# Three more tiles of each late layer split in high and low: a Compressed Interaction Network on eight cores

## The chip, the cores and the metric

One Trainium2 chip, eight NeuronCores, one program on all of them: the 2048 rows of the batch are dealt out, 256 to a core, and tables and weights go to each core. The metric is the device time of the slowest core, in microseconds (us). Engines: TensorE (PE; its weight loads are PEld), VectorE (DVE), ScalarE (ACT), GpSimd (POOL), and SyncE (SP), which issues most of the DMAs.

## What is computed

For each row of the batch 39 embeddings of 16 floats are looked up. Three layers follow, each on x0 (the 39 fields) and the layer before; 64 of the 128 outputs feed the next layer, the rest is summed over the 16 columns and goes with a dense input into a small MLP:

```python
for idx, (W, b) in enumerate(params):              # W: 39 x fields x 128
    z = jnp.einsum('bhd,bkd,hks->bsd', x0, xk, W) + b[None, :, None]
    z = jax.nn.relu(z)
    if idx != n_layers - 1:
        xk = z[:, :64, :]
        direct.append(z[:, 64:, :])
    else:
        direct.append(z)
z = jnp.sum(jnp.concatenate(direct, axis=1), axis=-1)
h = jnp.concatenate([z, dense_ctx], axis=1)        # 256 + 16 columns
h = relu(h @ W_top1 + b_top1); h = relu(h @ W_top2 + b_top2); y = h @ W_top3
```

All of it is float32.

## The kernel before

A core takes its 256 rows in 16 chunks of 16 rows, so every matmul has 256 columns (16 rows by 16 embedding columns). A layer is a sum over tiles of 128 products x0 * xk: VectorE multiplies the products, TensorE sums them against the weights into PSUM. Layer 0 has 7 tiles in two groups, layers 1 and 2 have 20 tiles each (`TK`), in four groups ("parts") of five (`GT`).

`SPLIT` (L55) says how many of a part's five tiles are split: 4 in part 0, 3 in parts 1 to 3. The rest stays whole (L780). The last tile of part 3 holds 64 rows alone and is stacked: its lower half of `high` is zero, its upper half holds the high part, and two matmuls on `low` (L802, L806) do all of it. The split weights are made at the start from staged loads (`split_weights`, L527, on ScalarE; `low_weights`, L641, on VectorE). `low` of part 0 is VectorE's (`is_dves`, L147), of parts 1 to 3 GpSimd's.

The order is written out by hand (`sequence`, L108): for a chunk c, the four parts of layer 1, then layer 0 of chunk c+1, then layer 2 of chunk c-1; at the end layer 1 of chunk 15, layer 2 of 14 and layer 2 of 15 follow each other with no layer 0 between. Each engine walks this list. TensorE sums a group's whole and high tiles in `sum_main` (L757), and its lows two groups later in `sum_lows` (L791, `LAG`); ahead of layer 2 of chunk 15 it sums all lows that are still owed and then the dense part of the MLP (`mlp_dense`, L810, matmuls at L818). VectorE multiplies group n into one of five product buffers, and waits first until the matmuls and the lows of group n-5 are done (L700 to L706); a low of its own comes behind the next group's product (L744 to L746). ScalarE makes the highs in the order of the groups and evicts the layers with bias and relu (L546, called by `activate0`, `activate1`, `activate2`): the three evictions of layer 1 wait for its last low matmul (L572), and those of layer 0 of the next chunk stand behind them. GpSimd makes its lows in order and issues table lookups in between (L488 to L500) until all 80 are out, during chunk 12. SP's loads of the next chunks wait for products.

Of the kernel before, what the change touches and what calls it, by code (L numbers as in the profile page):

```python
# [14 lines left out]
F32 = mybir.dt.float32  # L15
# [7 lines left out]
P = 128  # L23
# [34 lines left out]
WHOLES = TK - SPLITS  # L58
SPLIT_TILES = [(layer, (part + 1) * GT - SPLIT[part] + at) for layer in (1, 2) for part in range(PARTS) for at in range(SPLIT[part])]
WHOLE_TILES = [(layer, part * GT + at) for layer in (1, 2) for part in range(PARTS) for at in range(GT - SPLIT[part])]  # L60

PRODS = 5
HIGHS = 5
# [79 lines left out]
def is_stacked(part):  # L143
    return part == PARTS - 1
# [19 lines left out]
    return sum(m <= n and is_dves(GROUPS[m]) for m in SUBS)  # L164

def tiles_in(g):
    return len(PARTS0[g.part]) if g.layer == 0 else GT

def split_at(layer, part):

    return (layer - 1) * SPLITS + sum(SPLIT[:part])
# [7 lines left out]
def build(nc, dense_t_in, ids, table, w0_fwd, w0_swp, w12, small, wt1, wt2, out):  # L181
# [5 lines left out]
    with ctx:  # L187
        def sb(name, shape, dt=F32):
            return ctx.enter_context(nc.sbuf_tensor(name, shape, dt))
# [4 lines left out]
        def sem(name):  # L194
            return ctx.enter_context(nc.semaphore(name))
# [4 lines left out]
        w_whole = sb("w_whole", [P, 2 * WHOLES, S])  # L200
        w_high = sb("w_high", [P, 2 * SPLITS, S], F32R)
        w_low = sb("w_low", [P, 2 * SPLITS, S], F32R)
        ids_sb = sb("ids_sb", [P, 2, N_LOOKUPS], I32)
        rows_sb = sb("rows_sb", [P, N_LOOKUPS], I32)
        emb = sb("emb", [P, N_LOOKUPS, D])
# [78 lines left out]
        s_w0sum = sem("w0_summed")  # L284
        s_whigh = sem("w_high_ready")
        s_wlow = sem("w_low_ready")
        s_hzero = sem("lower_halves_zeroed")
        s_gather = [sem(f"looked_up{c}") for c in range(CHUNKS)]
        s_x0 = [sem(f"x0_stored{i}") for i in range(2)]
# [47 lines left out]
        def z_of(layer, c):  # L337
            return (z0, z1, z2[c % 2])[layer][:, 0:W]
# [3 lines left out]
            return prod[0:ROWS0 if g.layer == 0 else P, n % PRODS, 0:tiles_in(g), :]  # L342

        def prod_sub(s):
            return prod[:, SUBS[s] % PRODS, GT - SPLIT[GROUPS[SUBS[s]].part]:GT, :]

        def high_sub(s):
            part = GROUPS[SUBS[s]].part
            first = MAX_SPLIT + 1 - SPLIT[part] if is_stacked(part) else 0
            return high[:, s % HIGHS, first:first + SPLIT[part], :]  # L350

        def low_sub(s):
            return low[:, s % LOWS, 0:SPLIT[GROUPS[SUBS[s]].part], :]

        def piece(i):
            return slice(i * SPLITS, (i + 1) * SPLITS)
# [146 lines left out]
        def _(act):  # L503
# [23 lines left out]
            def split_weights(i):  # L527
                act.wait_ge(s_stage[i], STAGE_LOADS * 16)
                act.activation(w_high[:, piece(i), :], stage[i], ACT.Copy).then_inc(s_whigh, 1)
# [57 lines left out]
            for n, g in enumerate(GROUPS):  # L587
                if g.layer:
                    s = SUB_OF[n]
                    act.wait_ge(s_prod, n + 1)  # L590
                    if s >= HIGHS:

                        act.wait_ge(s_main, SUBS[s - HIGHS] + 1)
                        if pools_until(SUBS[s - HIGHS]):
                            act.wait_ge(s_low, pools_until(SUBS[s - HIGHS]))
                        act.wait_ge(s_dvelow, dves_until(SUBS[s - HIGHS]))
                    both = SPLIT[g.part] - is_stacked(g.part)
                    if is_stacked(g.part):
                        act.activation(high_sub(s)[HALF:P, both, :], prod_sub(s)[HALF:P, both, :], ACT.Copy)  # L599
                    act.activation(high_sub(s)[:, 0:both, :], prod_sub(s)[:, 0:both, :], ACT.Copy).then_inc(s_high, 1)  # L600
                if n == first_of(1, 0):
                    fill(FIRST_FILLS + 4)
                    fill(FIRST_FILLS + 5)
                if n == first_of(1, 0) + 1:
                    fill(FIRST_FILLS + 6)
                if n == last_of(1, 0):
                    split_weights(1)
                for c in range(CHUNKS):
                    if c and n == first_of(0, c) - (3 if c > 3 else 1):
                        copy_x0(c)  # L610
                    if n == min(last_of(0, c) + LAG, first_of(1, c) - 1):
                        activate0(c)
                        if c == 0:

                            for i in range(FIRST_FILLS + 2, FIRST_FILLS + 4):
                                fill(i)
                    if n == min(last_of(1, c) + LAG + 2, first_of(2, c) - 1):
                        activate1(c)
                    if n == min(last_of(2, c) + LAG + 2, len(GROUPS) - 1):
                        activate2(c)  # L620
# [11 lines left out]
        def _(dve):  # L632
# [104 lines left out]
            for n, g in enumerate(GROUPS):  # L737

                mine = n and GROUPS[n - 1].layer and is_dves(GROUPS[n - 1])
                if n == last_of(1, 0) + 1:  # L740
                    lows(n - 1)
                    low_weights(1)
                    mine = False
                multiply(n)  # L744
                if mine:
                    lows(n - 1)  # L746
                if n == last_of(0, 0):
                    low_weights(0)
                for c in range(CHUNKS):
                    if n == min(last_of(1, c) + LAG + 5, len(GROUPS) - 1):  # L750
                        reduce01(c)
                    if n == min(last_of(2, c) + LAG + 5, len(GROUPS) - 1):
                        reduce2(c)

        @block.tensor
        def _(pe):
            def sum_main(n):  # L757
# [9 lines left out]
                if g.layer == 0:  # L767
# [4 lines left out]
                        first = False  # L772
                    mm.then_inc(s_main, 1)
                    return
                many = GT - SPLIT[g.part]
                if g.chunk == 0 and first:
                    pe.wait_ge(s_whole[g.layer - 1], len(QUARTERS) * 16)
                    pe.wait_ge(s_wlow, g.layer)
                for at in range(many):
                    pe.matmul(acc, w_whole[:, whole_at(g.layer, g.part) + at, :],  # L780
                              prod_tiles(n)[:, at, :], start=first, stop=False)
                    first = False
                s = SUB_OF[n]
                pe.wait_ge(s_high, s + 1)
                for at in range(SPLIT[g.part] - is_stacked(g.part)):
                    for w in (w_high, w_low):
                        mm = pe.matmul(acc, w[:, split_at(g.layer, g.part) + at, :], high_sub(s)[:, at, :],  # L787
                                       start=False, stop=False)
                mm.then_inc(s_main, 1)

            def sum_lows(n):  # L791

                g = GROUPS[n]
                if g.layer == 0:
                    return
                s = SUB_OF[n]
                if is_dves(g):
                    pe.wait_ge(s_dvelow, dves_until(n))
                else:
                    pe.wait_ge(s_low, pools_until(n))  # L800
                for at in range(SPLIT[g.part]):
                    mm = pe.matmul(z_of(g.layer, g.chunk), w_high[:, split_at(g.layer, g.part) + at, :],  # L802
                                   low_sub(s)[:, at, :], start=False, stop=False)
                if is_stacked(g.part):

                    mm = pe.matmul(z_of(g.layer, g.chunk), w_low[:, split_at(g.layer, g.part) + at, :],  # L806
                                   low_sub(s)[:, at, :], start=False, stop=True)
                mm.then_inc(s_lowsum, 1)

# [150 lines left out]
```

## Time and profile before

| | |
|---|---|
| median of 3 runs | 346.31 us (343.8 to 362.69) |
| the profiled execution | 345.85 us, of it the slowest core's span 344.1 us |
| spans of the eight cores | 338.5 to 344.1 us |
| TensorE, weight loads | busy 325.9 us (95% of the span), 296.2 us |
| VectorE, ScalarE, GpSimd | busy 279.3, 193.9, 268.4 us |
| lows on GpSimd (L494) | 95 of 128x768, 178.2 us |
| chain that ended last | TensorE 83%, DMA 8%, GpSimd 3% |

The profile follows one execution on its slowest core. Times in its rows are in us from the start of the span; matmuls are pipelined and their ends are modelled. The chain of waits is the work that ended last, followed back from the last instruction and printed in order of time. "x4" is the number of instructions merged into a row. A bracket behind a row of a timeline is the idle time of the engine ahead of it and what ended it.

### The profile page before, as it was taken

The page shows a single profiled execution, that of the slowest core. Times are in us where ns is not written, and L with a number is a line of the kernel's source. Part 1 is how long each engine was busy: PE and PEld are TensorE (multiplying, and loading weights), DVE is VectorE, ACT ScalarE, POOL GpSimd, SP SyncE. Part 2 cuts the span into 40 slices and gives each one's busy share as a digit, 9 for nine tenths or more (in the row PEclk, how much of TensorE's full clock was granted, in tenths as well). Part 3 has the DMA queues.
Part 4 walks back from the last instruction along what each step waited for, and adds up shares of the span by engine and source line. Part 5 has one row for each costly group of instructions (what it writes and reads, how often), then busy time and mean ns, then how long its engine had stood idle before and what let it go on. Part 6 is the DMA issues. An engine that isn't in the chain of part 4 may idle for free.

```text
span 344.1 us, 6053 instructions; the slowest of 8 cores (338.5 to 344.1 us)
## 1 busy us (share of the span) xinstructions
PE 325.9 (95%) x2046; PEld 296.2 (86%) x2046; DVE 279.3 (81%) x243; ACT 193.9 (56%) x316; POOL 268.4 (78%) x183
## 2 busy tenths in 40 slices
PE   8789399799799999999999999999999999999997
PEld 7687289688699999999989898999999999999895
DVE  1378597685898898989898989999899899999740
ACT  5277163445547374838374756657474647474533
POOL 5448589889976999998989999998987656668560
PEclk9899789899899999999999999999999999999999
DMA  5774979999999999999999999999999999630000
GB/s 110 156 161 42 228 168 207 215 212 227 227 238 218 229 159 224 204 228 212 224 198 209 187 205 200 182 194 198 222 210 218 216 217 214 153 106 0 0 2 0
DMA packets 37773, 60.38 MB, mean 175 GB/s; under 512 B 22509, under 2 KB 27289, under 8 KB 37742
## 3 DMA queue, kind: packets, MB, share of 16 engines
q1 hardware_dynamic: 35006, 59.31, 79.9%
q0 software_dynamic: 2560, 0.66, 2.5%
q8 instruction: 16, 0.26, 0.4%
q14 instruction: 15, 0.12, 0.2%
q10 hardware_dynamic: 176, 0.02, 0.0%
HBM read 59.00 MB, written 0.97 MB: 174 GB/s over the span
## 4 chain that ended last, share of the span: by engine, by line
PE 83%; DMA 8%; POOL 3%; issue 3%; SPq 1%; DVE 1%; ACT 0%; POOLq 0%
PE z L770 14%; PE z_xk L780 14%; PE z_xk L787 14%; PE z L780 12%; PE z L787 12%; PE z_xk L802 7%; PE z L802 6%; DMA emb<-in_table_dram,rows_sb 4%; DMA pair<-x_rows 2%; POOL emb L467 2%; POOL low L494 1%; DMA x_rows<-emb 1%; PE z_xk L895 1%; DVE prod L707 1%; DMA ids_sb<-in_ids_dram 1%
## 5 line engine op out<-in xcount | busy, mean ns | idle before, releaser
L494 POOL TENSOR_TENSOR low<-prod,high 128x768 fp32r<-128x768 f32 x95 | 178.2, 1890 | 32.0 <-ACT high L600 30.7
L600 ACT ACTIVATE high<-prod 128x768 fp32r<-128x768 f32 (+2 forms) x128 | 106.1, 844 | 94.0 <-DVE prod L707 90.4
L467 POOL DMA_INDIRECT emb<-in_table_dram,rows_sb x80 | 89.0, 1112 | 30.1 <-issue 12.4
L707 DVE TENSOR_TENSOR prod<-xh,z_xk 128x1280 f32<-128x1280 f32 x64 | 93.4, 1480 | 15.6 <-POOL low L494 10.6
L707 DVE TENSOR_TENSOR prod<-xh,xk 128x1280 f32<-128x1280 f32 x64 | 93.3, 1479 | 11.5 <-issue 4.9
L770 PE MATMUL z<-prod,w_sb 117*128 117x256 f32 (+1 forms) x224 | 57.3, 400 | 7.3 <-DVE prod L707 6.8
L780 PE MATMUL z<-prod,w_whole 128*128 128x256 f32 x224 | 59.7, 383 | 2.1 <-DVE prod L707 1.7
L787 PE MATMUL z<-high,w_high 128*128 128x256 f32 x192 | 60.1, 343 | 1.1 <-ACT high L600 0.7
L787 PE MATMUL z_xk<-high,w_high 128*128 128x256 f32 x192 | 58.9, 337 | 0.0
L780 PE MATMUL z_xk<-prod,w_whole 128*128 128x256 f32 x224 | 58.8, 378 | 0.0
L770 PEld LDWEIGHTS z<-prod,w_sb 117*128 117x128 f32 (+1 forms) x224 | 43.1, 202 | 13.3 <-issue 7.8
L734 DVE TENSOR_TENSOR low<-prod,high 128x1024 fp32r<-128x1024 f32 (+1 forms) x33 | 47.6, 1441 | 2.7 <-ACT high L600 1.1
L787 PE MATMUL z<-high,w_low 128*128 128x256 f32 x192 | 48.5, 282 | 0.0
L787 PE MATMUL z_xk<-high,w_low 128*128 128x256 f32 x192 | 47.7, 279 | 0.0
L780 PEld LDWEIGHTS z<-prod,w_whole 128*128 128x128 f32 x224 | 38.0, 191 | 5.6 <-issue 2.2
L802 PE MATMUL z<-low,w_high 128*128 128x256 f32 x208 | 39.7, 305 | 2.0 <-POOL low L494 1.8
L787 PEld LDWEIGHTS z_xk<-high,w_high 128*128 128x128 f32 x192 | 36.2, 188 | 5.6 <-ACT high L600 4.3
L787 PEld LDWEIGHTS z<-high,w_high 128*128 128x128 f32 x192 | 36.6, 191 | 4.1 <-ACT high L600 1.5
L780 PEld LDWEIGHTS z_xk<-prod,w_whole 128*128 128x128 f32 x224 | 37.5, 188 | 3.0 <-issue 0.3
L787 PEld LDWEIGHTS z<-high,w_low 128*128 128x128 f32 x192 | 36.7, 191 | 1.5
L787 PEld LDWEIGHTS z_xk<-high,w_low 128*128 128x128 f32 x192 | 36.2, 189 | 1.4
L707 DVE TENSOR_TENSOR prod<-pair,x_ps 117x1024 f32<-117x1024 f32 (+1 forms) x30 | 31.2, 1078 | 7.6 <-DMA pair<-x_rows 6.0
(85 smaller groups left out, 279.9 us busy)
## 6 DMA issues: line engine op xcount, KB each, us to landing
xh<-x_rows SPq DMA_DIRECT2D x120, 160.0 KB
xh<-x_rows SPq DMA_DIRECT2D x45, 320.0 KB
pair<-x_rows SPq DMA_DIRECT2D x45, 273.0 KB
xh<-x_rows SPq DMA_DIRECT2D x15, 256.0 KB
x_three<-x_rows SPq DMA_DIRECT2D x45, 39.0 KB
xh<-in_w_dram SPq DMA_DIRECT2D x8, 192.0 KB
emb<-in_table_dram,rows_sb POOLq DMA_INDIRECT x80, 3.5
xh<-in_W_top_dram SPq DMA_DIRECT2D x2, 512.0 KB, 3.9
```

The source lines that it names most:

```text
L467: pool.indirect_dma_start(emb[:, at, :], None, table, bass.IndirectOffsetOnAxis(ap=rows_sb[:, at:at + 1], axis=0)).then_inc(s_gather[at // ...
L494: pool.tensor_tensor(low_sub(s), prod_sub(s), high_sub(s).bitcast(F32), ALU.subtract).then_inc(s_low, 1)
L600: act.activation(high_sub(s)[:, 0:both, :], prod_sub(s)[:, 0:both, :], ACT.Copy).then_inc(s_high, 1)
L707: dve.tensor_tensor(prod_tiles(n), one, other.unsqueeze(1).broadcast_to([rows, many, W]), ALU.mult).then_inc(s_prod, 1)
L734: dve.tensor_tensor(low_sub(s), prod_sub(s), high_sub(s).bitcast(F32), ALU.subtract).then_inc(s_dvelow, 1)
L770: mm = pe.matmul(acc, w0_sb[0:rows, t, :], prod_tiles(n)[0:rows, at, :], start=first, stop=t == T0 - 1)
L780: pe.matmul(acc, w_whole[:, whole_at(g.layer, g.part) + at, :], prod_tiles(n)[:, at, :], start=first, stop=False)
L787: mm = pe.matmul(acc, w[:, split_at(g.layer, g.part) + at, :], high_sub(s)[:, at, :], start=False, stop=False)
L802: mm = pe.matmul(z_of(g.layer, g.chunk), w_high[:, split_at(g.layer, g.part) + at, :], low_sub(s)[:, at, :], start=False, stop=False)
L895: mm = pe.matmul(h2_ps[m], wt2_sb[:, k, m * P:(m + 1) * P], h1[:, k, :], start=k == 0, stop=k == M1 - 1)
```

## The change

From layer 1 of chunk 13 on (`LATE_CHUNK`) four tiles are split in every part, so one more in each of parts 1, 2 and 3: seven passes of layers (layer 1 of chunks 13 to 15, layer 2 of chunks 12 to 15) with three tiles each. The six weight tiles for it (three of each layer) are split on chip, each by an instruction of its own: ScalarE makes the highs behind its first high of layer 1 of chunk 11, VectorE the lows behind its last product of that layer. TensorE waits for them once, at layer 1 of chunk 13. Highs, lows and products of a late group are sliced one tile wider. No load is added.

```diff
+LATE_CHUNK = 13
+LATE_SPLIT = 4
+MORE = [part for part in range(PARTS) if SPLIT[part] < LATE_SPLIT]
+def is_late(g):
+    return INDEX[g] >= first_of(1, LATE_CHUNK)
+def split_of(g):
+    return LATE_SPLIT if is_late(g) else SPLIT[g.part]
...
+        w_high_late = sb("w_high_late", [P, 2 * len(MORE), S], F32R)
+        w_low_late = sb("w_low_late", [P, 2 * len(MORE), S], F32R)
...
         def prod_sub(s):
-            return prod[:, SUBS[s] % PRODS, GT - SPLIT[GROUPS[SUBS[s]].part]:GT, :]
+            return prod[:, SUBS[s] % PRODS, GT - split_of(GROUPS[SUBS[s]]):GT, :]
...
+        def late_whole(layer, part):
+            return w_whole[:, whole_at(layer, part) + GT - LATE_SPLIT, :]
+        def split_weight(w, w_late, g, at):
+            more = split_of(g) - SPLIT[g.part]
+            if at < more:
+                return w_late[:, (g.layer - 1) * len(MORE) + MORE.index(g.part), :]
+            return w[:, split_at(g.layer, g.part) + at - more, :]
...
                     act.activation(high_sub(s)[:, 0:both, :], prod_sub(s)[:, 0:both, :], ACT.Copy).then_inc(s_high, 1)
...
+                if n == first_of(1, LATE_CHUNK - 2):
+                    for at, (layer, part) in enumerate((layer, part) for layer in (1, 2) for part in MORE):
+                        act.activation(w_high_late[:, at, :], late_whole(layer, part), ACT.Copy).then_inc(s_highlate, 1)
...
                 if n == last_of(0, 0):
                     low_weights(0)
+                if n == last_of(1, LATE_CHUNK - 2):
+                    dve.wait_ge(s_highlate, 2 * len(MORE))
+                    for at, (layer, part) in enumerate((layer, part) for layer in (1, 2) for part in MORE):
+                        dve.tensor_tensor(w_low_late[:, at, :], late_whole(layer, part),
+                                          w_high_late[:, at, :].bitcast(F32), ALU.subtract).then_inc(s_lowlate, 1)
...
-                many = GT - SPLIT[g.part]
+                many = GT - split_of(g)
...
                 s = SUB_OF[n]
+                if n == first_of(1, LATE_CHUNK):
+                    pe.wait_ge(s_lowlate, 2 * len(MORE))
                 pe.wait_ge(s_high, s + 1)
-                for at in range(SPLIT[g.part] - is_stacked(g.part)):
-                    for w in (w_high, w_low):
-                        mm = pe.matmul(acc, w[:, split_at(g.layer, g.part) + at, :], high_sub(s)[:, at, :],
+                for at in range(split_of(g) - is_stacked(g.part)):
+                    for w, w_late in ((w_high, w_high_late), (w_low, w_low_late)):
+                        mm = pe.matmul(acc, split_weight(w, w_late, g, at), high_sub(s)[:, at, :],
                                        start=False, stop=False)
...
-                for at in range(SPLIT[g.part]):
-                    mm = pe.matmul(z_of(g.layer, g.chunk), w_high[:, split_at(g.layer, g.part) + at, :],
+                for at in range(split_of(g)):
+                    mm = pe.matmul(z_of(g.layer, g.chunk), split_weight(w_high, w_high_late, g, at),
                                    low_sub(s)[:, at, :], start=False, stop=False)
```

`high_sub`, `low_sub` and the stacked matmul of L806 take `split_of` and `split_weight` in the same way.

## Rows read from the trace of the kernel before

**Rows 1.** Busy time by stretch: us, busy us (instructions) of each engine, clock, DMA.
```profile
280.00:300.00 20.00, 20.00 (x129) 18.36 (x129) 19.69 (x17) 12.03 (x19) 12.11 (x7) 1.00 0.84 189
310.00:320.00 10.00, 10.00 (x72) 9.50 (x71) 10.00 (x9) 5.01 (x7) 8.07 (x5) 1.00 0.00 0
```
**Rows 2.** Chain of waits in order of time: start, us, engine, output, line, count.
```profile
238.71 0.71 PE z L787 x6
...
276.28 0.86 PE z L780 x4
277.15 0.70 PE z L787 x6
...
309.21 0.94 PE z L787 x8
```
**Rows 3.** ScalarE by line and shape, late stretch, then the first 60 us.
```profile
L600 ACT ACTIVATE high<-prod 128x1024 fp32r<-128x1024 f32 x11 | 11.6, 1052 | 10.1 <-DVE prod L707 10.1
...
L519 ACT ACTIVATE low<-sel_sb 103x128 fp32r<-103x128 f32 x1 | 0.3, 309 | 0.0
```
**Rows 4.** Timeline of ScalarE: start, us, what, and the idle time before.
```profile
233.39 2.36 ACT L600 ACTIVATE high<-prod 128x512 fp32r<-128x512 f32 x3
...
275.65 0.85 ACT L600 ACTIVATE high<-prod 128x768 fp32r<-128x768 f32 x1 [3.02 <-DVE prod L707]
...
286.68 0.84 ACT L600 ACTIVATE high<-prod 128x768 fp32r<-128x768 f32 x1
```
**Rows 5.** Timeline of weight loading at part 2 of layer 2, chunk 12.
```profile
287.58 0.19 PEld L787 LDWEIGHTS z_xk<-high,w_high 128*128 128x128 f32 x1 [0.35 <-ACT high L600]
```
**Rows 6.** GpSimd by line and shape, whole span: count, busy us, mean ns, idle before.
```profile
L494 POOL TENSOR_TENSOR low<-prod,high 128x768 fp32r<-128x768 f32 x95 | 178.2, 1890 | 32.0 <-ACT high L600 30.7 <-issue 0.4
...
L479 POOL TENSOR_TENSOR rows_sb<-ids_sb 128x5 int32<-128x5 int32 x1 | 0.2, 198 | 1.6 <-DMA ids_sb<-in_ids_dram 1.6
```
**Rows 7.** Timeline of GpSimd, the lows of the last layers.
```profile
305.72 6.44 POOL L494 TENSOR_TENSOR low<-prod,high 128x768 fp32r<-128x768 f32 x3 [2.62 <-ACT high L600]
312.81 3.64 POOL L494 TENSOR_TENSOR low<-prod,high 128x768 fp32r<-128x768 f32 x2 [0.66 <-ACT high L600]
317.06 2.17 POOL L494 TENSOR_TENSOR low<-prod,high 128x768 fp32r<-128x768 f32 x1 [0.60 <-ACT high L600]
319.90 3.77 POOL L494 TENSOR_TENSOR low<-prod,high 128x768 fp32r<-128x768 f32 x2 [0.67 <-ACT high L600]
```
**Rows 8.** VectorE: its timeline, then one small difference by shape.
```profile
242.38 1.49 DVE L707 TENSOR_TENSOR prod<-xh,z_xk 128x1280 f32<-128x1280 f32 x1 [1.32 <-POOL low L494]
...
282.06 1.21 DVE L734 TENSOR_TENSOR low<-prod,high 128x1024 fp32r<-128x1024 f32 x1
...
289.59 2.74 DVE L734 TENSOR_TENSOR low<-prod,high 128x1024 fp32r<-128x1024 f32 x1
...
L662 DVE TENSOR_TENSOR x_two<-z,x_two 39x256 fp32r<-39x256 f32 x1 | 0.4, 428 | 4.2 <-ACT x_two L535 4.2
```
**Rows 9.** Chain of waits in order of time, the flush of lows and what follows.
```profile
323.30 1.05 PE z_xk L802 x9
324.46 1.05 PE z L818 x4
```
**Rows 10.** Weight loading at two long waits, then busy time and granted clock behind them.
```profile
62.18 0.41 PEld L802 LDWEIGHTS z<-low,w_high 128*128 128x128 f32 x3 [2.04 <-POOL low L494]
...
88.65 0.30 PEld L780 LDWEIGHTS z<-prod,w_whole 128*128 128x128 f32 x2 [1.84 <-issue]
89.67 0.19 PEld L787 LDWEIGHTS z<-high,w_high 128*128 128x128 f32 x1 [0.73 <-ACT high L600]
...
62.00:64.00 2.00, 1.82 (x7) 0.65 1.12 211
64.00:66.00 2.00, 2.00 (x6) 0.50 1.14 243
...
90.00:92.00 2.00, 2.00 (x11) 0.50 1.07 230
```

More of the change, by code:

```diff
@@ L286, in build @@
         s_wlow = sem("w_low_ready")
+        s_highlate = sem("late_w_high_ready")
+        s_lowlate = sem("late_w_low_ready")
         s_hzero = sem("lower_halves_zeroed")
@@ L344, in prod_sub @@
         def prod_sub(s):
-            return prod[:, SUBS[s] % PRODS, GT - SPLIT[GROUPS[SUBS[s]].part]:GT, :]
+            return prod[:, SUBS[s] % PRODS, GT - split_of(GROUPS[SUBS[s]]):GT, :]
         def high_sub(s):
-            part = GROUPS[SUBS[s]].part
-            first = MAX_SPLIT + 1 - SPLIT[part] if is_stacked(part) else 0
-            return high[:, s % HIGHS, first:first + SPLIT[part], :]
+            g = GROUPS[SUBS[s]]
+            first = MAX_SPLIT + 1 - split_of(g) if is_stacked(g.part) else 0
+            return high[:, s % HIGHS, first:first + split_of(g), :]
         def low_sub(s):
-            return low[:, s % LOWS, 0:SPLIT[GROUPS[SUBS[s]].part], :]
+            return low[:, s % LOWS, 0:split_of(GROUPS[SUBS[s]]), :]
+        def late_whole(layer, part):
[5 more added lines that the diff above has]
+            return w[:, split_at(g.layer, g.part) + at - more, :]
         def piece(i):
@@ L596, in _ @@
                         act.wait_ge(s_dvelow, dves_until(SUBS[s - HIGHS]))
-                    both = SPLIT[g.part] - is_stacked(g.part)
+                    both = split_of(g) - is_stacked(g.part)
                     if is_stacked(g.part):
@@ L800, in sum_lows @@
                     pe.wait_ge(s_low, pools_until(n))
-                for at in range(SPLIT[g.part]):
-                    mm = pe.matmul(z_of(g.layer, g.chunk), w_high[:, split_at(g.layer, g.part) + at, :],
+                for at in range(split_of(g)):
+                    mm = pe.matmul(z_of(g.layer, g.chunk), split_weight(w_high, w_high_late, g, at),
                                    low_sub(s)[:, at, :], start=False, stop=False)
                 if is_stacked(g.part):
-                    mm = pe.matmul(z_of(g.layer, g.chunk), w_low[:, split_at(g.layer, g.part) + at, :],
+                    mm = pe.matmul(z_of(g.layer, g.chunk), split_weight(w_low, w_low_late, g, at),
                                    low_sub(s)[:, at, :], start=False, stop=True)
```

## The prediction

> **What bounds the kernel now.** I read four views in this order: busy time by stretch, to see where the change acts; the chain of waits in order of time, to price TensorE's work; the timelines of ScalarE, GpSimd and VectorE, to see who hands what to whom; and the waits. I write (layer, chunk, part) for a group.
>
> The change acts from layer 1 of chunk 13 to the end. There TensorE is busy all the time, in 280 to 300 as in 310 to 320 us [rows 1], so the kernel is bound by TensorE. It does not follow that less matmul is less time: VectorE is busy 10.00 of 10 us in 310 to 320 [rows 1], and GpSimd's freedom, which the change would use, differs by stretch. With the table lookups over it is busy for 12.11 of 20 us in 280 to 300, but for 8.07 of 10 in 310 to 320 [rows 1]: behind (1,15,3) no layer 0 is left, so the groups that need lows follow each other faster.
>
> **TensorE's part.** A tile left whole is two instructions, a split one three. Four whole instructions take 0.86 us (0.215 each), eight split ones 0.94 (0.117) [rows 2]. So a whole tile costs 0.43, a split one 0.35, and a tile gains 0.08 us. Seven layer passes are late (layer 1 of chunks 13 to 15, layer 2 of 12 to 15), with three tiles each: 21 x 0.08 = 1.7 us gained at most. The order moves too: of each changed group's own turn 0.43 us of whole tile goes and 0.23 of split work comes, so the turn is 0.20 shorter, and 0.12 comes back two groups later with the lows.
>
> **ScalarE's part.** A high of parts 1 and 2 grows from 128x768 (0.84 us) to 128x1024 (1.05): +0.21 [rows 3, 4]. Mostly it is ready early and this is hidden. It is not hidden at part 2 of layer 2. There ScalarE first does six evictions, released by the last low matmul of layer 1, and only then the high of (2,12,2), at 286.68 [rows 4]; weight loading waits 0.35 us for it [rows 5]. After the change TensorE is there sooner by 0.20 (part 1) and 0.43 (one whole tile less ahead of the split ones), and the high comes 0.21 later: 0.84 us more wait. It happens twice, at (2,12,2) and (2,13,2). At (1,13,2) the high, 0.65 us early now (276.50 against 277.15) [rows 2, 4], becomes 0.2 late by the same shift. Up to the start of (2,14,0) five passes gain 5 x 0.24 = 1.2 and lose 2 x 0.84 and 0.2: a loss of 0.7 if each wait is paid in full. Some is not, as the lows of (1,15) still to come, worth 0.35, fall behind that start, and a wait that VectorE or ScalarE enters late is shorter. So the bounds are a gain of 1.7 (no wait) and a loss of 0.7; I take 0 to there.
>
> **GpSimd's part, which decides.** All 95 of its lows are 128x768, and two of them take 3.64 us where nothing else intrudes, 1.82 each [rows 6, 7]; a 128x1024 has no row. Bounds: unchanged below, and 1.82 x 4/3 = 2.43 above. The nearest row is its int32 addition of 5 elements, 0.198 us [rows 6]: so the fixed part is small, and an element costs (1.82 - 0.198) / 763 = 2.13 ns. That makes 1.82 + 256 x 2.13 = 2.37 us; I take 2.38.
>
> A second cost is VectorE's own low (part 0). It takes 1.21 us with GpSimd idle and 2.74 when GpSimd is at work, and three lows of GpSimd that it falls between take 6.44 instead of 3 x 1.82 = 5.46 [rows 7, 8]: the two exclude each other, and the one that waits gets its turn when the other's instruction ends. VectorE's products, with one operand in PSUM, stay at 1.49 beside GpSimd's lows [rows 8].
>
> Now the run that ends last. GpSimd is free until the high of (2,13,2) comes, at 305.72, and from there until 323.67 it makes eight lows: (2,13,2) and (2,13,3), then parts 1 to 3 of (1,15) and of (2,14). In it are gaps of 0.66, 0.60 and 0.67, together 1.9 us [rows 7]. TensorE asks for the eighth after six of the ten matmuls that start at 323.30 (9 at L802, then one at L806), at 324.0 [rows 9]: it is 0.3 us early. After the change the run starts 0.21 later (ScalarE's longer high), holds 8 x 2.38 = 19.04 us of lows and lets VectorE in twice, 2 x 1.21 = 2.42, all of it back to back, as every high is there before its turn: 305.93 + 19.04 + 2.42 = 327.4 instead of 323.67. Against that, the 1.9 us of gaps are used up. TensorE stands at these lows, in three stops I reckon of about 1.0 (lows of (1,15,3)), 0.8 and 1.9 us.
>
> Behind it everything shifts: layer 2 of chunk 15 must wait for that flush and for the dense matmuls of L818. The flush's last 5 matmuls take 0.58, to 328.0, where they ended at 324.46 [rows 9]: +3.5. The last pass gains 0.24 and waits for nothing (its last low would be ready at 335.9, wanted at 336.6). Queues alone: **+3.3 us**. With lows of 2.43 us it is +3.7; with 1.82 the stops vanish.
>
> The GPSIMD Engine Reference of the Trainium skill (section 3.1, side-by-side cycle accounting) gives 4497 ns for a two-input float addition of 2048 elements; half of it, as an estimate 2.25 us for this low, would make the eight lows 1.0 us shorter and the sum +2.3. By the same scaling 768 elements would be 1.69, and the rows here show 1.82, so I keep the row's price.
>
> **The clock.** The last two stops are 2.7 us with 0.5 of work between. Twice in the steady part of the trace TensorE stood that long: 2.04 us before 62.18, and 1.84 plus 0.73 before 89.67. Both times the granted clock fell to 0.50 (1.2 of 2.4 GHz) afterwards. The first time it is 0.65 in 62 to 64 and 0.50 in 64 to 66 [rows 10]: 0.70 + 1.00 = 1.7 us lost. Bounds: 0 and 1.7. The stop here is nearest to these two, so I take 1.7. It lands on the dense matmuls and the last pass, where nothing hides it.
>
> **What I cost at nothing.** The weights' split: six copies on ScalarE, by the row of 103x128 (0.309) 1.85 us [rows 3], ahead of the high of (1,11,1). That moves from 235.75 to 237.6, and TensorE wants it at 238.71 [rows 2, 4]. Queued behind the copies are that high, an x0 copy and, some 0.4 us late, the high of (1,11,2), which TensorE wants a whole group (2 us) after the first. Six differences on VectorE, each under the 0.43 of a 39x256 one [rows 8], so 1.3 to 2.6, plus up to 1.8 where GpSimd's low stands in the way; behind them wait the products of layer 0 of chunk 12. VectorE stands idle 1.32 us before its next group after these, (2,10,0) at 242.38, waiting for a low [rows 8], and TensorE sums what VectorE multiplies some two groups later. Without that cover it would be up to 4 us. TensorE's own wait for the late weights comes two chunks after them. No DMA is added, and SP's and POOL's queues pass nothing new.
>
> **The sum.** The profiled execution took 345.85 us with a span of 344.1, 0.5 under the median of 346.31, so I sum from it: 345.85 + 0 + 3.3 + 1.7 = 350.85, say **350.8 us**, 1.3% more than the median.
>
> **The rivals.**
> Faster: GpSimd's low grows little. The point that decides is a low of (324.0 - 305.93 - 2.42) / 8 = 1.96 us. Below it the flush is not late, the clock stays up, and TensorE's gain counts: 345.3 with the waits for the highs, 344.1 without. For it speaks only that no such row exists; against it, the slope.
> Unlucky order: VectorE's low of (1,14,0) comes up some 0.15 us before GpSimd's low of (2,12,2) ends (ScalarE needs 2.3 us for the highs between, the low takes 2.38). If GpSimd's next low goes first, VectorE's ends at 293.8 instead of 291.3, the products of (1,14,2) come late and TensorE stands 1.4 us more; with 2.43 us lows, 352.7. Over 353.2, 2% above the median, it takes a second fall of the clock or a delay in chunk 11 that I cost at nothing.
> No clock fall: the rest as forecast, 349.1. For it: the stop is in two pieces.
>
> **How the numbers follow.** GpSimd binds the tail: 0.72, of it 0.42 with the clock's fall (349.8 to 352) and 0.30 without (348 to 349.8). Unlucky order or worse: 0.14, of which 0.10 ends over 353.2. Low hidden or TensorE's gain real: 0.14, 344 to 347, with 0.02 for a gain past 339.4 that no step here would give. The range leaves out half of either outer case: 345.8 to 353.6. A measurement of this kernel tells about 2% from no change; by the same cases faster 0.02, same 0.88, slower 0.10.
>
> **What would show it.** In the changed profile: L494 at 128x1024 near 2.4 us (1.9 would sink the forecast); GpSimd without gaps from 306 to 327; weight loading waiting for GpSimd's lows at the two places ahead of L818 where now nothing waits; about 1 us of wait for the high at part 2 of layer 2; a clock under 1.00 behind it; chunk 11 unchanged in length. If the chunk 11 stretch grows, or L707 waits longer than now in chunk 14, the hidden costs were wrong. If TensorE waits for no low at all, the whole argument falls.

## The result, and the profile after

The changed kernel takes **359.4 us** (median of 5 runs) where the kernel before takes 344.6 (5 runs beside it): a ratio of **1.042** (95% interval 1.037 to 1.047), slower. One more run of each (376.5 and 362.7 us), in which some of the cores ran at a lower clock, is left out, and so are such runs of the kernels below. The prediction was 350.8 us, range 345.8 to 353.6; the time lies 5.8 us above the range. The profiled execution took 358.01 us with a span of 356.2, against 345.85 and 344.1.

Cutting both traces at the first matmul of layer 0 of each chunk shows where the time went. Us between the starts of matmuls, median over the eight cores:

| stretch | before | after | more |
|---|---|---|---|
| chunk 11 to 12 | 18.14 | 22.13 | +4.0 |
| chunk 12 to 13 | 18.14 | 19.86 | +1.7 |
| chunk 13 to 14 | 18.13 | 18.16 | 0.0 |
| chunk 14 to 15 | 18.13 | 18.54 | +0.4 |
| chunk 15 to the first dense matmul | 26.46 | 29.92 | +3.5 |
| from the first to the last dense matmul | 1.62 | 3.12 | +1.5 |
| from there to the end of the span | 18.03 | 19.59 | +1.6 |

There are two losses. One of 5.7 us is in chunks 11 and 12, where nothing but the weights' split is new, and where the prediction expected nothing. One of 7.0 us is from chunk 14 on, where it expected 5.0. Lines have moved with the diff: L494 is now L521 (GpSimd's lows; its lookups are now L494), L600 is L627, L707 is L737, L734 is L764, L770 is L805, L780 is L815, L787 is L824, L802 is L839, L818 is L855. L782 is new: the weights' differences.

**Chunk 11.** Timeline of VectorE after, then the view of the one line L782 (count: least/median/most ns of one), then busy time by stretch of 20 us (busy us of PE, PEld, DVE, ACT, POOL, then the granted clock).

```profile
234.62 2.87 DVE L737 TENSOR_TENSOR prod<-xh,xk 128x1280 f32<-128x1280 f32 x2
237.42 7.11 DVE L782 TENSOR_TENSOR w_low_late<-w_whole,w_high_late 128x128 fp32r<-128x128 f32 x6
244.44 2.07 DVE L737 TENSOR_TENSOR prod<-pair,x_ps 117x1024 f32<-117x1024 f32 x2
...
L782 DVE TENSOR_TENSOR w_low_late<-w_whole,w_high_late x6: 278/280/6047, 237.4 to 244.2; 128x128 fp32r<-128x128 f32 x6
...
220.00:240.00 20.00, 20.00 (x134) 18.47 (x133) 18.35 (x19) 13.03 (x26) 18.53 (x13) 1.00 0.97 224
240.00:260.00 20.00, 16.13 (x84) 14.01 (x83) 18.26 (x15) 8.61 (x14) 11.23 (x9) 0.83 0.88 188
```

The six differences take 7.11 us, and the products of layer 0 queued behind them start that much later. Five of the six take 0.28 to 0.33 us; the fifth takes 6.05. In the records it begins at 238.27 and ends at 244.32; on the eight cores it takes 6.04 to 6.05 us. What GpSimd does meanwhile, by its timeline:

```profile
237.82 0.95 POOL L494 DMA_INDIRECT emb<-in_table_dram,rows_sb  x1 [0.31 <-issue]
238.79 5.37 POOL L521 TENSOR_TENSOR low<-prod,high 128x768 fp32r<-128x768 f32 x3
```

The fifth difference came up during the lookup, 0.5 us before the first of three lows, and ended 0.16 us after the last. TensorE then has no product to multiply. Weight loading at that place, and then its busy time and the granted clock (the number after the five busy times):

```profile
245.77 1.36 PEld L805 LDWEIGHTS z<-prod,w_sb 117*128 117x128 f32 x4 [4.04 <-issue]
...
246.00:248.00 2.00, 2.00 (x5) 1.62 (x6) 2.00 (x3) 0.05 (x1) 0.00 (x0) 0.50 0.84 165
248.00:250.00 2.00, 2.00 (x8) 1.66 (x7) 2.00 (x3) 1.34 (x2) 0.72 (x1) 0.50 0.30 45
250.00:252.00 2.00, 2.00 (x8) 1.61 (x7) 2.00 (x2) 0.52 (x1) 1.64 (x2) 0.58 0.83 179
252.00:254.00 2.00, 2.00 (x17) 1.92 (x16) 1.57 (x2) 1.16 (x3) 1.41 (x2) 1.00 0.92 188
```

It waits 4.04 us, and behind the stop the clock is at 0.50 (1.2 of 2.4 GHz) to between 251 and 252: the +1.7 of the next stretch (2.9 on this core, which is one of two with a longer stretch at 0.50).

**The tail.** GpSimd's timeline and its lows by shape (these answer to [rows 6] and [rows 7]):

```profile
311.86 20.83 POOL L521 TENSOR_TENSOR low<-prod,high 128x1024 fp32r<-128x1024 f32 x8 [2.44 <-ACT high L627]
332.94 3.05 POOL L521 TENSOR_TENSOR low<-prod,high 128x1024 fp32r<-128x1024 f32 x1 [0.25 <-ACT high L627]
...
288.51 2.40 POOL L521 TENSOR_TENSOR low<-prod,high 128x1024 fp32r<-128x1024 f32 x1 [1.82 <-ACT high L627]
...
L521 POOL TENSOR_TENSOR low<-prod,high 128x768 fp32r<-128x768 f32 x74 | 136.6, 1860 | 13.8 <-ACT high L627 12.7 <-issue 0.4
L521 POOL TENSOR_TENSOR low<-prod,high 128x1024 fp32r<-128x1024 f32 x21 | 54.7, 2630 | 8.1 <-ACT high L627 8.1
```

Weight loading in the tail: the wait for the high at part 2 of layer 2, where [rows 5] has 0.35, and three waits for lows that the kernel before has not; then the stretches behind the last:

```profile
311.83 0.19 PEld L824 LDWEIGHTS z_xk<-high,w_high_late 128*128 128x128 f32 x1 [1.18 <-ACT high L627]
...
325.72 0.19 PEld L839 LDWEIGHTS z<-low,w_high_late 128*128 128x128 f32 x1 [0.42 <-POOL low L521]
...
330.41 0.19 PEld L839 LDWEIGHTS z_xk<-low,w_high_late 128*128 128x128 f32 x1 [0.60 <-POOL low L521]
...
332.74 0.19 PEld L839 LDWEIGHTS z_xk<-low,w_high_late 128*128 128x128 f32 x1 [1.79 <-POOL low L521]
...
332.00:334.00 2.00, 1.25 (x6) 1.11 (x7) 2.00 (x2) 0.81 (x1) 1.75 (x2) 0.90 0.00 0
334.00:336.00 2.00, 2.00 (x6) 1.55 (x5) 2.00 (x3) 0.79 (x1) 2.00 (x1) 0.50 0.03 8
336.00:338.00 2.00, 2.00 (x6) 1.17 (x5) 0.90 (x1) 1.32 (x3) 1.66 (x1) 0.50 0.00 0
338.00:340.00 2.00, 2.00 (x10) 1.91 (x10) 0.42 (x1) 0.67 (x2) 2.00 (x2) 0.50 0.00 0
340.00:342.00 2.00, 2.00 (x14) 1.83 (x14) 0.00 (x0) 0.00 (x0) 1.04 (x1) 0.89 0.00 0
```

Eight lows run without a gap for 20.83 us, TensorE waits for three of them, and behind the last the clock is low for over 6 us, on the dense matmuls and the last pass (3.4 to 10.2 us on the eight cores).

### The profile page after: what moved, and what is told of

The parts are those of the page before. It is cut to its first block, busy times and chain, and to the rows that moved or that the text cites. A ratio compares the mean times of both kernels' runs of the same rounds, so it can differ in the third digit from the quotient of the medians.

```text
span 356.2 us, 6108 instructions; the slowest of 8 cores (353.6 to 356.2 us)
## 1 busy us (share of the span) xinstructions
PE 331.1 (93%) x2067; PEld 299.5 (84%) x2067; DVE 286.6 (80%) x249; ACT 199.4 (56%) x322; POOL 284.0 (80%) x183
## 4 chain that ended last, share of the span: by engine, by line
POOL 40%; PE 26%; issue 20%; DMA 6%; DVE 3%; ACT 3%; SPq 1%; POOLq 0%; DVEq 0%; ACTq 0%
POOL low L521 26%; POOL emb L494 14%; PE z L805 6%; PE z_xk L824 5%; DMA emb<-in_table_dram,rows_sb 4%; PE z_xk L815 3%; PE z L824 3%; DVE prod L737 3%; PE z_xk L839 2%; DMA pair<-x_rows 2%; ACT high L627 2%; PE z L839 2%; PE z L815 2%; PE z_xk L932 1%; DMA ids_sb<-in_ids_dram 1%
## 5 line engine op out<-in xcount | busy, mean ns | idle before, releaser
L521 POOL TENSOR_TENSOR low<-prod,high 128x768 fp32r<-128x768 f32 (+1 forms) x95 | 191.2, 2030 | 21.9 <-ACT high L627 20.8
L627 ACT ACTIVATE high<-prod 128x768 fp32r<-128x768 f32 (+2 forms) x128 | 110.5, 878 | 94.6 <-DVE prod L737 92.8
L494 POOL DMA_INDIRECT emb<-in_table_dram,rows_sb x80 | 91.5, 1144 | 32.7 <-issue 11.2
L737 DVE TENSOR_TENSOR prod<-xh,xk 128x1280 f32<-128x1280 f32 x64 | 93.3, 1479 | 14.9 <-issue 5.3
L737 DVE TENSOR_TENSOR prod<-xh,z_xk 128x1280 f32<-128x1280 f32 x64 | 93.3, 1479 | 12.6 <-POOL low L521 10.1
L805 PE MATMUL z<-prod,w_sb 117*128 117x256 f32 (+1 forms) x224 | 61.8, 424 | 9.5 <-DVE prod L737 8.1
L805 PEld LDWEIGHTS z<-prod,w_sb 117*128 117x128 f32 (+1 forms) x224 | 45.8, 215 | 16.8 <-issue 10.3
L824 PE MATMUL z<-high,w_high 128*128 128x256 f32 x192 | 57.8, 332 | 1.0 <-ACT high L627 1.0
L824 PE MATMUL z_xk<-high,w_high 128*128 128x256 f32 x192 | 57.7, 330 | 0.0
L815 PE MATMUL z<-prod,w_whole 128*128 128x256 f32 x206 | 55.2, 380 | 2.1 <-DVE prod L737 1.9
L815 PE MATMUL z_xk<-prod,w_whole 128*128 128x256 f32 x200 | 54.4, 383 | 0.0
L824 PE MATMUL z_xk<-high,w_low 128*128 128x256 f32 x192 | 48.5, 283 | 0.0
L764 DVE TENSOR_TENSOR low<-prod,high 128x1024 fp32r<-128x1024 f32 (+1 forms) x33 | 45.5, 1380 | 3.5 <-ACT high L627 2.2
L824 PE MATMUL z<-high,w_low 128*128 128x256 f32 x192 | 47.8, 280 | 0.0
L839 PE MATMUL z<-low,w_high 128*128 128x256 f32 x208 | 39.3, 303 | 3.7 <-POOL low L521 3.7
L824 PEld LDWEIGHTS z_xk<-high,w_high 128*128 128x128 f32 x192 | 36.8, 192 | 4.7 <-ACT high L627 3.5
L824 PEld LDWEIGHTS z<-high,w_high 128*128 128x128 f32 x192 | 36.2, 189 | 3.9 <-ACT high L627 2.4
L815 PEld LDWEIGHTS z<-prod,w_whole 128*128 128x128 f32 x206 | 34.1, 188 | 4.9 <-issue 2.2
L824 PEld LDWEIGHTS z_xk<-high,w_low 128*128 128x128 f32 x192 | 36.8, 192 | 1.2
L824 PEld LDWEIGHTS z<-high,w_low 128*128 128x128 f32 x192 | 36.2, 189 | 1.3
L737 DVE TENSOR_TENSOR prod<-pair,x_ps 117x1024 f32<-117x1024 f32 (+1 forms) x30 | 31.1, 1077 | 7.3 <-DMA pair<-x_rows 5.7
L815 PEld LDWEIGHTS z_xk<-prod,w_whole 128*128 128x128 f32 x200 | 33.5, 191 | 2.7 <-issue 0.6
```

The source lines that it names most:

```text
L494: pool.indirect_dma_start(emb[:, at, :], None, table, bass.IndirectOffsetOnAxis(ap=rows_sb[:, at:at + 1], axis=0)).then_inc(s_gather[at // ...
L521: pool.tensor_tensor(low_sub(s), prod_sub(s), high_sub(s).bitcast(F32), ALU.subtract).then_inc(s_low, 1)
L737: dve.tensor_tensor(prod_tiles(n), one, other.unsqueeze(1).broadcast_to([rows, many, W]), ALU.mult).then_inc(s_prod, 1)
L764: dve.tensor_tensor(low_sub(s), prod_sub(s), high_sub(s).bitcast(F32), ALU.subtract).then_inc(s_dvelow, 1)
L805: mm = pe.matmul(acc, w0_sb[0:rows, t, :], prod_tiles(n)[0:rows, at, :], start=first, stop=t == T0 - 1)
L824: mm = pe.matmul(acc, split_weight(w, w_late, g, at), high_sub(s)[:, at, :], start=False, stop=False)
```

## The experiments

The first question was whether the two losses are separate, the next what made one difference take 6 us, and the last what the tail's 7 us are made of. Ratios are to the kernel before, run beside it.

**The weights' split alone.** Nothing is late; only the split on chip stays.

```diff
 def split_of(g):
-    return LATE_SPLIT if is_late(g) else SPLIT[g.part]
+    return SPLIT[g.part]
```

> Only the split of the six late weight tiles in chunk 11 is left of the change; no group uses them, and every sum is that of the kernel before. Theory A (in the changed kernel the 7.1 us that VectorE's six weight differences take make TensorE stand 4.0 us ahead of layer 0 of chunk 12, and the clock falls behind it, 1.7 us more): about +5.7 us, 350.8, with one difference of 6.05 us and layer 0 of chunk 11 to that of 12 at 22.1 us instead of 18.1. Theory B (the prediction's: the weights' split is hidden and all of the loss is the wider lows of the last layers): 345.1, and chunk 11 stays at 18.1.

Measured: 350.7 us, ratio 1.021 (1.018 to 1.024). Chunk 11 takes 22.13 us and chunk 12 20.29, the rest is as before. The view of the one line:

```profile
L782 DVE TENSOR_TENSOR w_low_late<-w_whole,w_high_late x6: 278/279/6040, 236.9 to 243.7; 128x128 fp32r<-128x128 f32 x6
```

So the first loss is the split's own, with no group split wider.

**The differences behind layer 2 of chunk 11.** That is 26 us later, and the last place before layer 1 of chunk 13, which needs them; the late splits are as in the change.

```diff
-                if n == last_of(1, LATE_CHUNK - 2):
+                if n == last_of(2, LATE_CHUNK - 2):
```

> The changed kernel with VectorE's six weight differences moved behind its last product of layer 2 of chunk 11, where GpSimd has nothing to do for 4 us. Theory A: the 5.7 us of chunk 11 are gone, and what is left is the end: 3.5 us of GpSimd's longer lows, 0.4 in chunk 14 and 3.0 of a lower clock behind the stops, so about 352. If the weights cost nothing (theory B): as the changed kernel, 359.

Measured: 351.3 us, 1.022 (1.019 to 1.025). Chunks 11 and 12 are at 18.14 and 18.13; from chunk 15 to the dense matmuls 29.93, dense 1.95, to the end 20.5. The six differences and the two last stretches:

```profile
263.24 1.29 DVE L782 TENSOR_TENSOR w_low_late<-w_whole,w_high_late 128x128 fp32r<-128x128 f32 x6
...
320.00:330.00 10.00, 8.02 (x31) 6.01 (x29) 8.06 (x6) 5.42 (x8) 9.41 (x5) 0.71 0.01 2
330.00:340.00 10.00, 10.00 (x60) 9.55 (x59) 0.84 (x2) 0.48 (x2) 2.33 (x1) 0.78 0.00 0
```

Where GpSimd's lows don't intrude, all six cost 1.29 us, and TensorE none of it. Each half of the loss is now alone in one kernel: 2.1% in the first and 2.2% in this one, together about the 4.2% of the change.

**Two differences instead of six, at the first place.** As in the first experiment, with one 128x384 difference for each layer, so that both have begun before the lows.

```diff
-                    for at, (layer, part) in enumerate(...):
-                        dve.tensor_tensor(w_low_late[:, at, :], late_whole(layer, part), ...
+                    for layer in (1, 2):
+                        first = whole_at(layer, MORE[0]) + GT - LATE_SPLIT
+                        some = slice((layer - 1) * len(MORE), layer * len(MORE))
+                        dve.tensor_tensor(w_low_late[:, some, :], w_whole[:, first:first + 2 * len(MORE) - 1:2, :], ...
```

> As the run with the weights' split alone, but VectorE's six differences of 128x128 are two of 128x384, at the same place. Theory A1 (a difference that asks for its operands when a table lookup of GpSimd is over 0.35 us old is kept out until the lookup and all lows right behind it are through; an earlier one goes ahead): the two start at about 0.4 us before and 0.15 us into the lookup, so neither is caught: 0.55 us each, 345.1 us. Theory A2 (any difference that meets a run of three lows loses to all three): the second one still ends by the first low, or stands 5.4 us: 345 or 351. Theory A3 (the stall belongs to the count of small instructions, not to the phase): 345 too, but then no run of another count shows a stall.

Measured: 344.9 us, 1.001 (0.9995 to 1.003); chunk 11 takes 18.13 us.

```profile
L784 DVE TENSOR_TENSOR w_low_late<-w_whole,w_high_late x2: 544/545/546, 240.2 to 240.7; 128x384 fp32r<-128x384 f32 x2
```

The same place, the same data, 1.01 us in all and no loss. Where the instruction stands in VectorE's order is not the cause; what counts is what GpSimd is at when it comes up.

**The differences behind layer 0 of chunk 12.** As in the first experiment, but asked for when GpSimd is already at its three lows.

```diff
-                if n == last_of(1, LATE_CHUNK - 2):
+                if n == last_of(0, LATE_CHUNK - 1):
```

> As the run with the weights' split alone, but VectorE's six differences stand behind the two products of layer 0 of chunk 12 instead of ahead of them. They then start about 0.6 us into the first of GpSimd's three lows, not in a lookup. Theory A (a difference that asks during a low gets its turn when that low ends; one that asks in a lookup with a low right behind it loses to the whole run): one or more waits of up to 1.8 us each, none near 6; and as layer 0 is multiplied first, TensorE does not stand: 345. Theory B (whoever meets a run of three lows loses to all of it): one difference of about 4.8 us. TensorE has 5 us in hand for what comes behind, so 345 to 347 by B too; the records tell, not the time.

Measured: 348.7 us, 1.011 (1.007 to 1.014). Timelines of VectorE and GpSimd:

```profile
240.46 5.90 DVE L782 TENSOR_TENSOR w_low_late<-w_whole,w_high_late 128x128 fp32r<-128x128 f32 x6
...
239.80 5.39 POOL L521 TENSOR_TENSOR low<-prod,high 128x768 fp32r<-128x768 f32 x3
```

VectorE asked inside the first low and got no turn when it ended, nor when the second did; one difference takes 4.9 us. The loss appears a chunk later: 22.37 us from chunk 12 to 13, +4.2. The 345 to 347 us that I expected missed: I had reckoned with 5 us of slack there, and of the 5.90 us only 1.7 were covered.

**One difference of 128x768 at that place.** For this and the next kernel there is a profile and no ratio; the rows of both are of core 5.

```diff
-                    for at, (layer, part) in enumerate(...):
-                        dve.tensor_tensor(w_low_late[:, at, :], late_whole(layer, part), ...
+                    dve.tensor_tensor(w_low_late[:], w_whole[:, 1:1 + 2 * len(MORE), :], w_high_late[:].bitcast(F32), ...
```

> As the run with the six differences behind layer 0, but one difference of 128x768 in their place (with other weights; nothing uses it). It starts about 0.6 us into the first of three lows, when the other two wait in GpSimd's queue. Theory S (a small instruction is passed over, a large one gets its turn when the running low ends): about 1.2 us of wait and 0.95 of work, 2.2 us. Theory Q (lows that GpSimd has already in its queue when VectorE asks all go first): 4.7 us of wait and 0.95, 5.6 us.

```profile
237.90 5.55 DVE L781 TENSOR_TENSOR w_low_late<-w_whole,w_high_late 128x768 fp32r<-128x768 f32 x1
...
237.22 5.40 POOL L521 TENSOR_TENSOR low<-prod,high 128x768 fp32r<-128x768 f32 x3
```

An instruction six times as large, asked 0.68 us into the first low, also waits for all three (they end at 242.62). It is not the size of the difference, nor the number of them, that makes it wait.

**A lookup between the first and the second low.** As in the experiment with two differences, with one change in GpSimd's loop: the lookup that came ahead of the three lows comes behind the first.

```diff
+                if GROUPS[SUBS[s]] in ((1, LATE_CHUNK - 2, 0), (1, LATE_CHUNK - 2, 1)):
+                    some = GROUPS[SUBS[s]].part == 1
```

> As the run with two differences of 128x384 ahead of layer 0, but the table lookup that came before GpSimd's three lows of layer 1 of chunk 11 comes between the first and the second of them. The first low then starts at about the time of the first difference, and the second difference asks while it runs. Theory Q: the lookup parts the run, so VectorE gets its turn when the first low ends: the second difference takes about 2 us, 1.5 of it wait. Theory B (whoever meets GpSimd at work waits until it has nothing left): about 6 us. Neither moves the end much if it is 2 us.

```profile
237.32 2.86 DVE L786 TENSOR_TENSOR w_low_late<-w_whole,w_high_late 128x384 fp32r<-128x384 f32 x2
...
237.46 1.83 POOL L521 TENSOR_TENSOR low<-prod,high 128x768 fp32r<-128x768 f32 x1
239.45 1.10 POOL L494 DMA_INDIRECT emb<-in_table_dram,rows_sb  x1 [0.16 <-issue]
240.57 3.62 POOL L521 TENSOR_TENSOR low<-prod,high 128x768 fp32r<-128x768 f32 x2
```

Now VectorE waits for one low only: its first difference takes 2.40 us and the second 0.54, beside the lookup. (It was the first that met the low, and not the second, as I had expected.) With the lows parted, the wait is one low long and not three. Of the 2.86 us TensorE pays 1.2, in chunk 12.

**The tail without its end.** Late splits up to layer 1 of chunk 15 only (12 of the 21 tiles); this and the next three kernels have the differences behind layer 2 of chunk 11.

```diff
 def is_late(g):
-    return INDEX[g] >= first_of(1, LATE_CHUNK)
+    return first_of(1, LATE_CHUNK) <= INDEX[g] < first_of(1, CHUNKS - 1)
```

> The changed kernel with the differences moved as before, and only four of the seven passes late: layer 1 of chunks 13 and 14, layer 2 of 12 and 13. Layer 1 of chunk 15 and layer 2 of 14 and 15 keep three split tiles. Theory A: GpSimd's last run of lows is nearly as short as before, its stops and the lower clock are gone, and TensorE gains and loses at the highs about the same: 345 to 346. If the wider lows cost time at any place: 348 or more.

Measured: 345.8 us, 1.006 (1.002 to 1.010): chunk 14 +0.4, chunk 15 up to the dense matmuls +0.85, and no lower clock. Twelve split tiles bring no gain but a loss of 1.3 us. Weight loading at part 2 of layer 2, where [rows 5] has 0.35:

```profile
285.66 0.19 PEld L824 LDWEIGHTS z_xk<-high,w_high_late 128*128 128x128 f32 x1 [1.21 <-ACT high L627]
```

The wait is 1.21 us in the second pass too, and in both stretches weight loading waits for no low of GpSimd, so it is not the wider lows that cost the 1.3 us.

**The same without part 2 of layer 2,** the place of that wait.

```diff
 def split_of(g):
-    return LATE_SPLIT if is_late(g) else SPLIT[g.part]
+    return LATE_SPLIT if is_late(g) and (g.layer, g.part) != (2, 2) else SPLIT[g.part]
```

> The run with four late passes, without the fourth split tile in part 2 of layer 2, whose high comes behind six evictions. Theory A (that run's 1.3 us over the kernel before are waits for this high, 0.84 us more in each of two passes, less what TensorE gains): the weight loading's wait there falls from 1.2 to 0.5 us, layer 0 of chunk 14 to that of 15 from 18.56 to 18.2 us, and the time to 345.0 or a little less. Rival (GpSimd's two wider lows in the last run cost it): still 346.

Measured: 346.8 us, 1.006 (1.004 to 1.009): no better, and chunk 14 takes 18.95 us where I expected 18.2. The wait fell to 0.55, but another took its place:

```profile
287.56 0.19 PEld L824 LDWEIGHTS z_xk<-high,w_high 128*128 128x128 f32 x1 [0.55 <-ACT high L627]
...
289.79 3.08 DVE L764 TENSOR_TENSOR low<-prod,high 128x1024 fp32r<-128x1024 f32 x1 [0.35 <-ACT high L627]
...
294.33 0.30 PEld L815 LDWEIGHTS z<-prod,w_whole 128*128 128x128 f32 x2 [0.26 <-DVE prod L737]
295.42 0.19 PEld L824 LDWEIGHTS z<-high,w_high_late 128*128 128x128 f32 x1 [0.79 <-ACT high L627]
```

The timing shifted, VectorE's low of (1,14,0) fell behind a low of GpSimd and took 3.08 us instead of 1.29, and (1,14,2) came late. That is the prediction's unlucky order, in a kernel it was not made for. In the last chunk (27.24 us up to the dense matmuls, against 27.30) the time came back too: by the starts of the matmuls 0.2 us at the high of (1,15,2) and 0.3 at the last low ahead of the dense matmuls.

**The whole tail, with TensorE kept busy.** Matmuls with the identity, into a PSUM tile that nothing then reads, stand in the two long stops: two ahead of the lows of (2,14,2), seven ahead of those of (2,14,3).

```diff
+                for _ in range({Group(2, CHUNKS - 2, 2): 2, Group(2, CHUNKS - 2, 3): 7}.get(g, 0)):
+                    pe.matmul(x0_ps[:, 0:P], ident[:], ident[:], start=True, stop=True)
```

> The run with the moved differences, and TensorE multiplies an identity into an unused bank 2 times ahead of the lows of (2,14,2) and 7 times ahead of those of (2,14,3), where it stands 0.6 and 1.8 us for GpSimd. Nothing else changes. Theory A (3.0 us of the end's loss are a granted clock of 0.50 that follows these stops): the clock stays at 1.00, and the time goes from 352 to about 349. Rival (the end is late because of GpSimd's lows alone, and the lower clock falls in time that waits anyway): 351 to 352.

Measured: 348.8 us, 1.013 (1.009 to 1.016), against 1.022 without them. Chunk 15 to the dense matmuls is the same 29.94 us, but dense and end are back at 1.62 and 17.85.

```profile
320.00:330.00 10.00, 9.96 (x70) 8.86 (x69) 7.90 (x6) 5.61 (x8) 9.41 (x5) 1.00 0.01 2
330.00:340.00 10.00, 10.00 (x67) 9.37 (x67) 1.01 (x3) 3.79 (x8) 4.38 (x2) 1.00 0.00 0
```

From the dense matmuls on that is 3.0 us less (1.62 + 17.85 against 1.95 + 20.5): the price of the clock. On core 5 it fell all the same, for 3.4 us, and the end took 19.5; on the other seven it stayed at 1.00 up to the last matmul.

**The last low given to VectorE.** The low of (2,14,3) is VectorE's, so GpSimd's run is seven long.

```diff
-    return g.part == 0 or (g.layer == 1 and g.chunk == 0 and g.part == PARTS - 1)
+    return g.part == 0 or (g.layer == 1 and g.chunk == 0 and g.part == PARTS - 1) or g == (2, CHUNKS - 2, PARTS - 1)
```

> The run with the moved differences, and the low of (2,14,3), the last that the flush ahead of the dense matmuls waits for, is VectorE's instead of GpSimd's. Theory A (the end waits for the eighth of GpSimd's lows in a row): seven lows are left, the flush waits 1.5 to 2 us less, the clock may stay up: 347 to 350. Rival (the lows are late because highs or products are): 352, unchanged.

```profile
305.64 18.52 POOL L521 TENSOR_TENSOR low<-prod,high 128x1024 fp32r<-128x1024 f32 x7 [2.48 <-ACT high L627]
...
322.63 1.49 DVE L737 TENSOR_TENSOR prod<-xh,z_xk 128x1280 f32<-128x1280 f32 x1 [2.31 <-ACT z_xk L573]
...
325.30 0.19 PEld L839 LDWEIGHTS z_xk<-low,w_high_late 128*128 128x128 f32 x1 [0.57 <-DVE low L764]
```

Two runs, 347.6 and 348.9 us, are too few for a ratio. Chunk 15 to the dense matmuls is 28.68 us instead of 29.93, 1.25 better where I expected 1.5 to 2. The run's length counts. The stop is shortened, not gone: VectorE's low (1.22 us, from 324.03) stands behind its next product, which waits 2.31 us for ScalarE, and TensorE waits 0.57 us for that low.

## Why the prediction was wrong, and where it was right

**The step that failed** is the one in "What I cost at nothing": that the weights' differences take VectorE "1.3 to 2.6, plus up to 1.8 where GpSimd's low stands in the way", 4.4 us at most, under cover. They took 7.11; TensorE stood 4.0 us and then lost 1.7 us by the lower clock. The differences alone were sized well (1.29 us for six where nothing intrudes). What failed is the rule used for the waiting, taken from [rows 7] and [rows 8]: "the one that waits gets its turn when the other's instruction ends". Where GpSimd's three lows of chunk 11 stood directly in line, VectorE got its turn when the last of them ended: 6.05, 4.9 and 5.55 us for one instruction in three kernels, and 2.40 where a lookup parted the lows. The trace of before had the row to price it by. GpSimd's timeline there, at the place of the new differences, shows three lows in one piece:

```profile
240.30 5.42 POOL L494 TENSOR_TENSOR low<-prod,high 128x768 fp32r<-128x768 f32 x3
```

Beside them VectorE did layer 0's products, which read an operand from PSUM and were not held; nothing with two SBUF operands stood there until the last of them was all but over. I read the interference off places where one low of GpSimd was in the way and did not look at how many stood in line at the new place. The bound from above should have been all three, 5.4 us on top of 1.3 to 2.6. The GPSIMD Engine Reference of the Trainium skill (section 1, specifications) names the SBUF interfaces as shared with VectorE, with contention for instructions of two SBUF inputs; the traces agree, in that the differences were held (6.05 us instead of 0.28) and the products with a PSUM operand were not (1.49 us beside the lows, [rows 8]).

The cover was named about rightly: of 7.11 us 3.1 were hidden (4.0 reached TensorE), elsewhere 1.7 of 5.90 and of 2.86. That "without that cover up to 4 us" is the 4.0 that came, with the cover in place, is a coincidence. The prediction named its own test for this step: chunk 11 unchanged in length. It grew from 18.14 to 22.13. It also named what a time over 353.2 would take, a second fall of the clock or a delay in chunk 11, and gave that end a chance of 0.10; both came.

With the differences out of the way the kernel takes 351.3 us, 0.5 from the forecast, and that is luck in part: the rest of the change cost 6.8 us there instead of 5.0, and the runs of the kernel before beside it took 344.5 where the sum started from 345.85.

**The clock** at the end was right in kind, and a term of the sum was mis-sized: 3.0 us measured (with TensorE kept busy against without) where 1.7 was taken. The stretch at the lower clock was longer than the one of [rows 10]: 0.50 from 334 to 340, where there it was 0.65 and 0.50 over 4 us. The upper bound, 1.7, was that one row's loss, and too low. A second fall, behind chunk 11, was not in the sum.

**TensorE's part,** taken at 0 between a gain of 1.7 and a loss of 0.7, is no gain either: with 12 of the 21 tiles late the kernel loses 1.3 us (chunk 14 +0.4, then +0.85), which is beyond the bound of 0.7, and beyond the 0.9 that the same working gives for its four passes (4 x 0.24 gained, 2 x 0.84 and 0.2 lost). The reason given, the wait for the high at part 2 of layer 2, was right in size (0.35 + 0.84 reckoned, 1.18 to 1.21 measured). Taking that wait away did not give the gain back, since another came in its place.

**GpSimd's part** held. A low of 128x1024 takes 2.40 us where nothing intrudes (2.38 reckoned from the slope). The estimate from the GPSIMD Engine Reference of the Trainium skill (section 3.1) was 2.25; the measurement is nearer to the rows' price. The eight lows run for 20.83 us without a gap (21.5 reckoned), TensorE stops at the three places named, for 0.42, 0.60 and 1.79 us (1.0, 0.8 and 1.9 reckoned), and the stretch up to the dense matmuls grew by the 3.5 us that were reckoned up to there. The stops are smaller in part because the wait for the high of (2,13,2), 1.18 us, comes out of the same 3.5. The order at (1,14,0) was the lucky one, as forecast: VectorE's low there took 1.29 us.

So 350.85 lacked 5.7 us in chunks 11 and 12, 1.3 of the clock at the end, and some 0.6 in chunks 14 and 15: 358.4, against 358.01 of the profiled execution. The median, 359.4, is 1.4 above that execution, and this account does not reach it.

**What stays open** is by what rule VectorE is passed over. That a low of GpSimd stands ready is not enough. In the tail of the changed kernel VectorE's low of (2,14,0) came up at 320.93, inside a low of GpSimd. It went ahead of GpSimd's next low, though the high for that one had been there since 319.45, and GpSimd's low took 3.39 us instead of 2.40, the same on all eight cores:

```profile
320.93 2.48 DVE L764 TENSOR_TENSOR low<-prod,high 128x1024 fp32r<-128x1024 f32 x1
...
322.28 3.39 POOL L521 TENSOR_TENSOR low<-prod,high 128x1024 fp32r<-128x1024 f32 x1
```

So the prediction's rule held there. One low stood ready behind the running one (the high of the next but one ended at 322.03); in chunk 11 two stood ready when VectorE asked. No run changes that number alone, so that it decides is a guess. Nor is it shown why the fifth difference was held 0.5 us ahead of the first low, while a lookup still ran. But that too could be read before: in the trace of the kernel before, on core 1, a low of VectorE that came up during a lookup, 0.53 us ahead of a low of GpSimd, lost to it and took 3.46 us instead of 1.21:

```profile
104.75 3.46 DVE L734 TENSOR_TENSOR low<-prod,high 128x1024 fp32r<-128x1024 f32 x1
...
105.28 1.85 POOL L494 TENSOR_TENSOR low<-prod,high 128x768 fp32r<-128x768 f32 x1
```

A form with the late splits only where no wait follows (parts 1 and 3 of layer 1, before chunk 15) was not tried: four tiles of 0.08 us are below what can be measured. No kernel here was faster than the one before.

## What to carry to other kernels

Before putting new VectorE work with two SBUF operands beside GpSimd, count how many GpSimd instructions stand in line at that place, and take the whole line, not one of them, as the bound of the wait. Let such work begin ahead of the line: at the same place two large differences that both began before it cost nothing, six small ones, of which the fifth met it, cost about 6 us. A step that is costed at nothing because it is hidden needs a bound from above for the wait it can meet, and if it can stop TensorE, the lower clock that follows belongs into the sum.

## What the runs showed that I had not expected

One 128x128 difference of 0.28 us took 6.05 us, the same on eight cores. VectorE got no turn between the three lows of GpSimd in chunk 11, and did get one between those of the tail. And a few identity matmuls in two stops of 0.6 and 1.8 us took 3.0 us off the end, by the clock alone (0.71 and 0.78 in the two stretches from 320 to 340 us without them, 1.00 with them).
